# Products of zeros on TensorE between the layout changes of a bitonic sort

## The diff under test

Behind each turn TensorE runs f32 products of zeros (128 x 128 by 256 columns) into bank 4 of PSUM, which the sort does not use. Their number is worked out from the number of stages that VectorE has ahead: none, 2, 5, 9, 12, 15, 18, 21, 24 and 27 behind the ten turns to columns, and 18 behind each of the nine turns to lanes, 295 in all. The projection that followed the turn to columns now stands behind its products of zeros; the one that follows the turn to lanes stands ahead of them.

```diff
+    STAGE_US, FILL_US = 1.4, 0.45
...
+            def keep_busy(stages):
+
+                for _ in range(int((stages * STAGE_US - 1.5) / FILL_US)):
+                    nc.tensor.matmul(acc[:, 4, 0:256], zero32[:, 0:P], zero32, start=True, stop=True)
+
             pe.wait_ge(s_turns, 1)
             for k in range(LANE_LEVELS + 1, LEVELS + 1):
                 to_columns(k)
+                keep_busy(k - LANE_LEVELS)
                 if k < LEVELS:
                     if k - LANE_LEVELS <= NA:
                         project(2 * (k - LANE_LEVELS - 1))
                     to_lanes(k)
                     if k - LANE_LEVELS <= NA:
                         project(2 * (k - LANE_LEVELS - 1) + 1)
+                    keep_busy(LANE_LEVELS)
```

## The program it belongs to

```python
edge_index = jnp.stack([src, dst])
x = _layernorm(x + _L0_gnn_ref(x, qW, kW, vW, src, dst), axis=-1)
x = _layernorm(x + _L1_gnn_ref(x, edge_index, W, att_src, att_dst, bias), axis=-1)
# both layers: per edge a score from x[src] and x[dst],
# exp, divided by its sum over the edges of one node,
# then segment_sum of weight * value per node
```

## The kernel as it stood

| | before |
|---|---|
| median of three executions | 2331.65 us |
| the profiled execution | 2329.14 us |
| its span | 2327.5 us |
| VectorE busy | 1975.3 us (85%) |
| TensorE busy | 1643.2 us (71%) |
| share of the chain that ended last: VectorE | 56% |
| share of the chain that ended last: TensorE | 18% |
| granted TensorE clock, 30 to 60 us | 0.54 |
| granted TensorE clock, 210 to 240 us | 0.50 |
| granted TensorE clock, 270 to 300 us | 0.98 |

### Profiler output for the unedited kernel

One profiled execution on the slowest core, in us unless ns is written; L12 is line 12 of the kernel. 1 busy time (PEld: TensorE's weight loads), 2 busy tenths in 40 slices (PEclk: granted clock), 3 DMA queues, 4 the chain that ended last, 5 costly groups with the idle time before them and its releaser, 6 DMA issues.

```text
span 2327.5 us, 46498 instructions
## 1 busy us (share of the span) xinstructions
PE 1643.2 (71%) x16530; PEld 982.0 (42%) x16530; DVE 1975.3 (85%) x1656; ACT 1576.9 (68%) x2163; POOL 608.2 (26%) x297
## 2 busy tenths in 40 slices
PE   2432578888899999999956666765566765666663
PEld 1322258888555555555533222324222333323332
DVE  9788589999799999999971899981799991699995
ACT  1110058888687888788845788874888882888882
POOL 1000000000111111111100465650365660265551
PEclk7655789999899999999978799997899997799998
DMA  1000036655566666666610222210122210122220
GB/s 38 1 0 0 0 133 241 239 234 236 146 113 102 111 104 112 101 111 102 115 23 23 67 82 70 76 42 24 53 82 71 76 55 11 52 81 72 75 69 21
DMA packets 220497, 195.65 MB, mean 84 GB/s; under 512 B 103494, under 2 KB 184518, under 8 KB 220352
## 3 DMA queue, kind: packets, MB, share of 16 engines
q1 hardware_dynamic: 138352, 173.13, 23.2%
q0 software_dynamic: 82000, 20.49, 9.2%
HBM read 104.69 MB, written 88.85 MB: 83 GB/s over the span
## 4 chain that ended last, share of the span: by engine, by line
DVE 56%; issue 19%; PE 18%; ACT 3%; SPq 1%; DVEq 1%; DMA 0%; POOL 0%; ACTq 0%; POOLq 0%
DVE chosen L1419 24%; DVE wts L1253 6%; DVE hot L1213 6%; PE acc L682 6%; DVE key L1125 4%; DVE wts L1248 4%; DVE key L1126 3%; DVE cnt L1242 3%; PE acc L781 2%; PE acc L844 2%; PE acc L608 2%; PE acc L772 1%; PE acc L690 1%; ACT u_row L978 1%; PE acc L718 1%
## 5 line engine op out<-in xcount | busy, mean ns | idle before, releaser
L1419 DVE SCALAR_TENSOR_TENSOR chosen<-u_row,knee,acc 128x1664 f32<-128x1664 f32 (+1 forms) x450 | 807.5, 1875 | 19.4 <-ACT c_side L1042 15.4
L562 POOL TENSOR_TENSOR chosen<-chosen,c_side 128x1664 f32<-128x1664 f32 (+1 forms) x150 | 486.4, 3243 | 444.1 <-ACT chosen L1049 444.1
L844 PE MATMUL acc<-chosen,v_sb 128*32 128x384 f32 (+1 forms) x4800 | 450.0, 517 | 14.0 <-DVE chosen L1419 12.2
L535 POOL DMA_DIRECT2D counts<-cnt x125 | 110.7, 886 | 1062.7 <-DVE cnt L1242 803.6
L829 PE MATMUL acc<-ident,c 128*128 128x128 bf16 x1875 | 138.2, 227 | 275.0 <-DVE chosen L1419 245.5
L1046 ACT ACTIVATE chosen<-u_row,neg_knee 128x1664 f32<-128x1664 f32 (+1 forms) x150 | 244.4, 1629 | 100.2 <-PE acc L844 100.2
L1213 DVE TENSOR_TENSOR hot<-stair,vals 128x4096 bf16<-128x4096 bf16 x128 | 281.9, 2274 | 0.5 <-DVE hot L1204 0.5
L682 PE MATMUL acc<-hot 128*128 128x128 bf16 x4096 | 251.7, 220 | 32.1 <-DVE hot L1213 32.0
L829 PEld LDWEIGHTS acc<-ident,c 128*128 128x128 bf16 x1875 | 112.1, 102 | 379.4 <-DVE chosen L1419 346.7
L690 PE MATMUL acc<-qk_all 32*128 32x512 f32 x2000 | 248.9, 471 | 7.9 <-ACT wts L939 2.9
L682 PEld LDWEIGHTS acc<-hot 128*128 128x128 bf16 x4096 | 230.6, 98 | 53.3 <-ACT held L930 50.4
(11 more groups left out here) (195 smaller groups left out, 1674.7 us busy)
## 6 DMA issues: line engine op xcount, KB each, us to landing
snaps<-held SPq DMA_DIRECT2D x128, 512.0 KB, 3.3
r_in<-snaps SPq DMA_DIRECT2D x626, 64.0 KB, 2.1
c<-counts SPq DMA_DIRECT2D x75, 416.0 KB, 3.2
c<-counts SPq DMA_DIRECT2D x75, 384.0 KB, 3.1
counts<-cnt POOLq DMA_DIRECT2D x125, 160.0 KB, 3.5
out_dram<-chosen SPq DMA_DIRECT2D x1, 1152.0 KB
edge<-in_src_dram SPq DMA_DIRECT2D x1, 390.6 KB
edge<-in_dst_dram SPq DMA_DIRECT2D x1, 390.6 KB
```

The source lines that it names most:

```text
L562: nc.gpsimd.tensor_tensor(out_w, out_w, c_side[:, n % 2, 0:w], ALU.mult).then_inc(s_pooled, 1)
L844: last = nc.tensor.matmul(acc[HS * h:HS * h + HS, q, 0:w], h_sb[:, b, HS * h:HS * h + HS], chosen[:, (n * HEADS + h) % WS, q * w:(q + 1) * w],
L1419: nc.vector.scalar_tensor_tensor(chosen[:, (n * HEADS + h) % WS, 0:w], u_row[:, h, GFROM[c] * P:GFROM[c] * P + w], knee[:, b, h:h + 1], ps ...
```

## Forecast, written ahead of the run

The prediction took the sort as one serial chain across VectorE, TensorE and ScalarE, with turns slowed by TensorE's half-speed clock. Savings of 15, 3 and 1 us sum to 19 us, giving 2312.5 us, range 2305 to 2324 us.

## Measured

Faster: a run takes 0.79% less time than it did.

The changed kernel took 2313.98 us (median of four executions, 2310.84 to 2314.6) against 2331.48 us of the kernel before (2328.85 to 2333.91): the ratio is 0.9921, its 95% interval 0.9908 to 0.9933, so the change saves 17.5 us by the medians. The forecast was 2312.5 us.

A forecast was written before the change was run, and what follows sets the result against it.

The forecast's parts named there:

- the clock would stay at 1.00: TensorE between the sort's turns: fills keep it at work, so its clock holds 1.00 and a fill takes 0.434 us.
- nine turns to columns: Sort: each turn takes 1.74 us instead of 3.78, its two waits shrink about 1.7 us together; 15 us saved.
- six turns to lanes: Sort: half the passes, only six of nine turns slow today; 0.45 us saved each, 3 us in all.
- the transposes behind the sort: Just behind the sort: the transposes give 1 us.
- The sum of 19 us: Whole kernel: savings on turns to columns (15 us), turns to lanes (3 us) and transposes (1 us) together.
- the products fit narrowly: Gaps between turns: 18 products (7.8 us) plus projection (0.7 us), 8.5 us, fit in 8.69 us; some turns tenths late.
- The other side: Sort: clock at lower level, fills take 0.87 us and overrun VectorE's stages, kernel near 2440 us; slower by over 0.2%: 0.07.

## Looking back

### Why the prediction was right

In this sort VectorE exchanges keys, and between its stages TensorE changes their layout: a turn to columns is eight f32 products, a turn to lanes eight transposes. The main cause of the gain is that TensorE's clock stands at 1.00 when such a turn is released. The granted clock was 0.50 to 0.67 in stretches of 30 us through most of the sort before, and is 0.99 to 1.00 from 90 to 240 us in the changed kernel (0.97 to 1.00 in a second profile); a turn to columns takes 2.05 us instead of 3.78, and VectorE, which does the same work, waits less. The sort ends 19.1 us earlier. That the clock and not the products of zeros does it is seen where a third of the products was run: of three turns behind the same 3.74 us pause, one ran at 1.00 and took 2.05 us, the other two at 0.50 and took 3.78.

Step by step, by the first profiles of both kernels:

- That the clock would stay at 1.00 through the products of zeros: right, 1.00 in each 30 us window from 90 to 210 us.
- That nine turns to columns would gain 15 us, 1.7 each: right. The stretches that begin with one shrank by 105.93 - 90.95 = 14.98 us, and in the round shown by 12.47 - 10.75 = 1.72 us. The turn itself was forecast at 1.74 us and took 2.05; the sum did not use that figure.
- That six turns to lanes would gain 0.45 us each, 3 us: too small. Each round gained up to 0.65 us, seven rounds gained, and the sum was 94.24 - 90.09 = 4.15 us. How 0.45 us was worked out is not said; it fits the first half of a turn, for which VectorE's wait fell from 0.94 to 0.48 us, while the exchange on the second half began 1.77 us instead of 2.41 behind the start of the turn, 0.64 us sooner.
- That the transposes behind the sort would give 1 us more: this step failed. To the first rank sum 0.77 us was gained and over that sum 0.71 us, but over the second 1.70 us was lost, since the clock fell to 0.50 while it ran (8.80 us instead of 7.11). Net, these stages lost 0.2 us; in a second profile of the changed kernel they neither gained nor lost (25.96 us, 25.94 before).
- The sum of 19 us: the start of the attention stage, which follows the sort and its count tables, came 18.9 us earlier, as 14.98 + 4.15 - 0.22 makes it. That it comes so close is luck in part: the turns to lanes gave 1.15 us more than forecast and the stages behind the sort 1.22 us less. The measured medians differ by 17.5 us, and by 20.4 us when both kernels were timed again, so that the distance of 1.5 us from the forecast time says little.
- That the products fit narrowly: right, with 0.24 us to spare ahead of most turns to columns. No round shows a late turn. The forecast named 18 products as the most ahead of a projection; there are 21 in one round, and they and the projection ended 0.28 us ahead of the turn to lanes.
- The other side, products that run at the lower level and push the kernel to some 2440 us: it did not come, but products that began at a lower clock did make turns late. With the products behind the turns to lanes alone the clock fell before they began (0.62 and 0.53 in the two windows from 92 to 96 us), the projection took 1.54 us instead of 0.84 and the 18 products 8.81 us instead of 7.93 in the round shown, the turns to columns came late, and of the 15.8 us gained behind those turns 6.6 us were lost again: 2322.51 us. With the products behind the turns to columns alone it was 2327.94 us.

### What to carry to other kernels

Where a short TensorE step sits on a serial chain of another engine, read the granted clock in the window of that step; if it is 0.50, the step may take nearly twice its time (3.78 against 2.05 us here), and products that nobody reads, run in the gaps, can win that back. Here the gaps had to be filled in the whole cycle and nearly up to the release: with only the gaps behind turns to lanes or only those behind turns to columns filled, the sort became 9.2 or 4.1 us shorter instead of 19.1, and a third of the products in all gaps gave nothing that could be measured in the total (2331.37 us, 2330.83 before). Count them by their duration at a clock of 1.00 (7.93 us for 18 here) and leave a margin, because products that begin at a lower clock can run past the gap and make the chain wait (8.81 us for 18 of them here, at 0.53 in their first 2 us).

### What was not expected of the hardware

The same pause did not always end at the same clock. With a third of the products, three turns to columns stood behind 3.74 us of an idle TensorE and 12 instructions of zeros before that: one found 1.00, the other two 0.50. The second rank sum, one of the product groups behind the sort, stood behind 3.70 us of pause each time and took 7.11 us in both profiles of the kernel before and 8.80 us in both of the changed one. The transposes behind the sort, after 2.35 us of pause, took 1.23 us at a granted clock of 1.00 in one profile of the changed kernel and 1.79 us at 0.61 in the other. So the clock behind the same pause differed between two runs of one kernel, and with a third of the products between rounds of one run. Here a step behind such a pause is therefore worth a range (2.05 to 3.78 us for that turn to columns) and not a number.

A turn that goes straight on from other work gained nothing by it: with one short product just ahead of each turn, and none in the rest of the gaps, a turn to columns took 3.78 us at a granted clock of 0.50, as without it.
